# Writing out the 64 routed-head iterations, with the last layer norm inside the last head

**Trace summary.** The page is one execution under the profiler, slowest core; times in us unless marked ns, Lnnn a source line. Parts: engine busy times, 40 slices in busy tenths (PEclk is TensorE's granted clock), DMA queues, the critical chain, the costliest instruction groups (busy, mean ns, idle before and its releaser), DMA issues. The chain is left out here.

```text
span 3278.9 us, 58476 instructions
## 1 busy us (share of the span) xinstructions
PE 3015.6 (92%) x15506; PEld 2295.5 (70%) x15506; DVE 2470.4 (75%) x6552; ACT 1579.5 (48%) x3806; POOL 1498.7 (46%) x2131
## 2 busy tenths in 40 slices
PE   7898888889877489999999999999999999999995
PEld 4555555555443278888888888888888888888884
DVE  4565576666554378888888888888888888888886
ACT  2456656666654234444444444444444444444444
POOL 2223333333332245555455545545555555555556
PEclk8899999999976589999999999999999999999998
DMA  4222212211100130111011010111010101011011
GB/s 120 79 72 63 83 43 74 91 48 58 44 23 23 65 135 26 38 55 39 34 59 36 28 67 26 38 55 39 26 67 26 38 26 68 26 38 58 35 38 64
DMA packets 61582, 169.71 MB, mean 52 GB/s; under 512 B 12433, under 2 KB 26129, under 8 KB 50705
## 3 DMA queue, kind: packets, MB, share of 16 engines
q1 hardware_dynamic: 61456, 168.28, 14.6%
HBM read 132.06 MB, written 35.65 MB: 51 GB/s over the span
## 5 line engine op out<-in xcount | busy, mean ns | idle before, releaser
L1594 PE MATMUL psB<-whl,cT 128*128 128x512 f32 x3120 | 776.9, 397 | 4.4 <-DVE vacc L1476 3.1
L1594 PE MATMUL psB<-whl,xhlB 128*128 128x512 f32 x3072 | 746.4, 392 | 0.5 <-DVE part L1472 0.3
L1594 PEld LDWEIGHTS psB<-whl,cT 128*128 128x128 f32 x3120 | 579.5, 188 | 143.0 <-DVE vacc L1476 8.0
L1594 PEld LDWEIGHTS psB<-whl,xhlB 128*128 128x128 f32 x3072 | 577.9, 188 | 128.8 <-DVE part L1472 1.8
L1404 ACT ACTIVATE weighted<-psB,go 128x256 f32<-128x256 f32 x1040 | 429.7, 470 | 380.3 <-PE psB L1594 361.0
L1358 POOL TENSOR_TENSOR total<-weighted 128x256 f32<-128x256 f32 x260 | 191.6, 737 | 856.3 <-ACT weighted L1404 822.1
L1476 DVE SCALAR_TENSOR_TENSOR vacc<-psB,gs,vacc 128x128 f32<-128x128 f32 x1536 | 435.2, 342 | 46.0 <-PE psB L1594 41.5
L758 DVE TENSOR_REDUCE nmx<-psA 128x1 f32<-128x128 f32 (+3 forms) x512 | 245.9, 485 | 289.3 <-PE psA L1000 285.4
L1358 POOL TENSOR_TENSOR total<-total,weighted 128x256 f32<-128x256 f32 x520 | 400.6, 770 | 72.9 <-ACT weighted L1404 41.4
L1414 ACT ACTIVATE vhl<-vsum 128x128 fp32r<-128x128 f32 x256 | 79.5, 311 | 467.7 <-DVE vsum L1511 467.7
L584 ACT ACTIVATE pT<-psA 128x384 f32<-128x384 f32 (+1 forms) x384 | 200.1, 522 | 164.7 <-PE psA L1022 131.9
(11 more groups left out here) (189 smaller groups left out, 5013.4 us busy)
## 6 DMA issues: line engine op xcount, KB each, us to landing
xhlB<-routed_input SPq DMA_DIRECT2D x65, 1024.0 KB, 4.8
stage<-in_wf SPq DMA_DIRECT2D x8, 2304.0 KB, 9.9
split_heads<-raw SPq DMA_DIRECT2D x30, 512.0 KB, 2.8
q<-split_heads SPq DMA_DIRECT2D x192, 64.0 KB, 2.2
k<-split_heads SPq DMA_DIRECT2D x192, 64.0 KB, 2.3
routed_input<-xhl SPq DMA_DIRECT2D x8, 1024.0 KB, 3.9
x_in<-in_x SPq DMA_DIRECT2D x8, 512.0 KB, 3.9
x<-in_x SPq DMA_DIRECT2D x8, 512.0 KB, 4.5
```

The lines of the kernel that those rows point to most:

```text
L1594: last = mm(out, stationary(s), moving(m), start=(k == 0), stop=(k == n - 1))
```

**Timings so far.**

| What | Before |
|---|---|
| median of 3 runs | 3286.9 us (3277.95 to 3290.91) |
| the profiled execution: its own time, its span | 3280.64 us, 3278.9 us |
| PE busy | 3015.6 us (92%), 15506 matmuls |
| DVE busy | 2470.4 us (75%) |
| ACT busy | 1579.5 us (48%) |
| POOL busy | 1498.7 us (46%) |
| instruction fetches, both queues | 126 packets, 1.42 MB |

**Task.**

```python
H, E, P, K = (8, 8, 128, 2)              # 8 heads, 8 experts a head
gate_v = _get_sel_gate(x, sel_v_w, rs)   # top 2 of 8 per token and head, dense
gate_o = _get_sel_gate(x, sel_o_w, rs)
q = jnp.einsum('bsd,hpd->bhsp', x, q_w.reshape(H, P, D))
k = jnp.einsum('bsd,hpd->bhsp', x, k_w.reshape(H, P, D))
xv = jnp.einsum('bsd,hedp->bshep', x, v_w.reshape(H, E, D, P))
v = jnp.einsum('bshep,bshe->bhsp', xv, gate_v)
att = jax.nn.softmax(jnp.einsum('bhqp,bhkp->bhqk', q, k) * SCALE, axis=-1)
ctx = jnp.einsum('bhqk,bhkp->bqhp', att, v)
weighted = ctx[:, :, :, None, :] * gate_o[..., None]
out = jnp.einsum('bshep,hepd->bsd', weighted, o_w.reshape(H, E, P, D))
...
x = _layernorm(x + out, axis=-1)
```

**Modification.** The loops over heads and batches become Python loops, so every engine has all 64 iterations as its own code, and each wait compares with a constant. The block `last_norm` goes. Its statistics, root and scaling become `norm(batch)` on VectorE, GpSimd and ScalarE, called inside the last head's iterations for batches whose sums are complete, and behind the last outputs for the batches that are left; its tiles hold one batch instead of eight. GpSimd's steps of a batch wait until ScalarE has finished the batch before. SyncE stores a batch between the loads of the last head. The new tiles and semaphores are declared in `routed_heads` and left out here, and so are small edits of the same kind.

```diff
@@ -1304,17 +1320,24 @@
             what = [x for x in TURN if before(x, VCH, OCH) <= c][-1]
             return what[0] == "v", int(what[1]), c - before(what, VCH, OCH)
 
-        def heads(eng, body, last_outputs):
-
-
-            with eng.Fori(0, FH // 2) as hh:
-                for parity in range(2):
-                    h = hh * 2 + parity
-                    first = hh * (2 * B) + parity * B
-                    body(parity, 1 - parity, h, 0, B - 1, first)
-                    with eng.Fori(1, B) as b:
-                        body(parity, parity, h, b, b - 1, first + b)
+        def heads(eng, body, last_outputs, begin={}, inside={}):
+
+
+            for h in range(FH):
+                for b in range(B):
+                    extra = {}
+                    if h == FH - 1 and b == 2:
+                        extra = begin
+                    if h == FH - 1 and b > 2:
+                        extra = {k: (lambda f=f, b=b: f(b)) for k, f in inside.items()}
+                    body(h % 2, (1 - h % 2) if b == 0 else h % 2, h, b, (b - 1) % B, h * B + b, **extra)
             last_outputs(FH * B)
+
+        def b_is_first(b):
+            return b == 0
+
+        def batch_of(tile, batch):
+            return tile[:, batch]
 
         @block.sync
@@ -1328,17 +1351,29 @@
             for b in range(B):
                 sp.dma_start(acc[:, b].rearrange("p t d -> p (t d)"), dram["x3"][b]).then_inc(acc_loaded, 16)
             sp.wait_ge(first_split, len(FIRST))
-            with sp.Fori(0, FH) as h:
+            def next_x(h, b):
+                sp.wait_ge(chunk_ps, h * (B * CHUNKS) + b * CHUNKS + value_chunk(NT - 1, VCH - 1) + 1)
+                sp.dma_start(xhl[:].rearrange("p a k t -> p (a k t)").bitcast(F32),
+                             dram["xs"][(b + 1) % B]).then_inc(x_loaded, 16)
+
+            def store(batch):
+                sp.wait_ge(out_ready, batch + 2)
+                sp.dma_start(dram["out"][batch].rearrange("(t p) d -> p t d", p=P), batch_of(acc, batch)).then_inc(out_stored, 16)
+
+            for h in range(FH):
 
                 sp.wait_ge(w_split, h * B + 1)
-                sp.dma_start(stage[:], dram["wf"][bass.ds((h + 1) % FH, 1)].rearrange("o p n -> p (o n)")).then_inc(w_loaded, 16)
-                with sp.Fori(0, B) as b:
-
-                    sp.wait_ge(chunk_ps, h * (B * CHUNKS) + b * CHUNKS + value_chunk(NT - 1, VCH - 1) + 1)
-                    sp.dma_start(xhl[:].rearrange("p a k t -> p (a k t)").bitcast(F32),
-                                 dram["xs"][bass.ds((b + 1) % B, 1)].rearrange("o p n -> p (o n)")).then_inc(x_loaded, 16)
+                sp.dma_start(stage[:], dram["wf"][(h + 1) % FH]).then_inc(w_loaded, 16)
+                for b in range(B):
+                    next_x(h, b)
+                    if h == FH - 1 and b > 2:
+                        store(b - 3)
+            store(B - 3)
+            store(B - 2)
+            store(B - 1)
             sp.wait_ge(x_loaded, 16 * (FH * B + 1))
             sp.wait_ge(w_loaded, 16 * (FH + 1))
+            sp.wait_ge(out_stored, 16 * B)
 
@@ -1347,7 +1382,25 @@
             pool.sem_inc(added, NT * ADDS)
 
             g.memset(whl[1][:, :, 2 * QW + VW:].bitcast(F32), 0.0).then_inc(zeroed, 1)
+            g.memset(mhalf[:], -0.5).then_inc(norm_const, 1)
+            g.memset(eps[:], LN_EPS).then_inc(norm_const, 1)
+            g.memset(zero[:], 0.0).then_inc(norm_const, 1)
+            pool.wait_ge(norm_const, 3)
+            pool.sem_inc(rstd_ready, 1)
+            pool.sem_inc(out_ready, 1)
+            pool.sem_inc(var_ready, 1)
             pool.wait_ge(acc_loaded, 16 * B)
+
+            def norm(batch):
+                pool.wait_ge(var_ready, batch + 2)
+                pool.wait_ge(out_ready, batch + 1)
+                g.tensor_tensor(out=ve[:], in0=mv[:, :, 1], in1=eps[:], op=ALU.add).then_inc(norm_step, 1)
+                pool.wait_ge(norm_step, batch * 3 + 1)
+                g.tensor_tensor(out=rstd[:], in0=ve[:], in1=mhalf[:], op=ALU.pow).then_inc(norm_step, 1)
+                pool.wait_ge(norm_step, batch * 3 + 2)
+                g.tensor_tensor(out=shift[:], in0=mv[:, :, 0], in1=rstd[:], op=ALU.mult).then_inc(norm_step, 1)
+                pool.wait_ge(norm_step, batch * 3 + 3)
+                g.tensor_tensor(out=shift[:], in0=zero[:], in1=shift[:], op=ALU.subtract).then_inc(rstd_ready, 1)
 
             def outputs(batch, i, last=False):
                 for t in range(NT):
@@ -1362,27 +1415,32 @@
                     pool.wait_ge(added, done + E // 2 - 1)
                     g.tensor_tensor(out=total[:], in0=total[:], in1=part[:, t, 0, :], op=ALU.add).then_inc(added, 1)
                     pool.wait_ge(added, done + E // 2)
-                    if isinstance(batch, int):
-                        dst = acc[:, batch, t, :]
-                    else:
-                        dst = acc[:, bass.ds(batch, 1), t, :].rearrange("p o n -> p (o n)")
+                    dst = acc[:, batch, t, :]
                     g.tensor_tensor(out=dst, in0=dst, in1=total[:], op=ALU.add).then_inc(added, 1)
 
-            def iteration(parity, before, h, b, previous, i):
+            def iteration(parity, before, h, b, previous, i, early=None):
+                if early is not None:
+                    early()
                 pool.wait_ge(w_loaded, h * 16 + 32)
-                if isinstance(b, int):
+                if b_is_first(b):
                     outputs(previous, i)
 
-                cols = slice(0, SLICE) if isinstance(b, int) else bass.ds(b * SLICE, SLICE)
+                cols = slice(b * SLICE, (b + 1) * SLICE)
                 hi = whl[1 - parity][:, 0, cols]
                 g.tensor_copy(hi, stage[:, cols]).then_inc(w_hi, 1)
                 pool.wait_ge(w_hi, i + 1)
                 g.tensor_tensor(out=whl[1 - parity][:, 1, cols], in0=stage[:, cols], in1=hi.bitcast(F32),
                                 op=ALU.subtract).then_inc(w_split, 1)
-                if not isinstance(b, int):
+                if not b_is_first(b):
                     outputs(previous, i)
 
-            heads(pool, iteration, lambda i: outputs(B - 1, i, last=True))
+            def last_outputs(i):
+                norm(B - 3)
+                outputs(B - 1, i, last=True)
+                norm(B - 2)
+                norm(B - 1)
+
+            heads(pool, iteration, last_outputs, inside={"early": lambda b: norm(b - 3)})
 
         @block.scalar
@@ -1433,6 +1491,8 @@
                 exp(0)
                 outputs(1, i)
                 exp(1)
+                if middle is not None:
+                    middle()
                 value_hi(2)
                 probs_hi(0)
                 probs_hi(1)
@@ -1446,11 +1506,22 @@
                 context_hi(0)
                 context_hi(1)
 
+            def norm(batch):
+                act.wait_ge(rstd_ready, batch + 2)
+                for t in range(NT):
+                    tile = batch_of(acc, batch)[:, t, :]
+                    last = a.activation(tile, tile, ACT.Identity, bias=shift[:, t:t + 1], scale=rstd[:, t:t + 1])
+                last.then_inc(out_ready, 1)
+
             def last_outputs(i):
                 for t in range(NT):
                     outputs(t, i, last=True)
-
-            heads(act, iteration, last_outputs)
+                    if t == 0:
+                        norm(B - 3)
+                norm(B - 2)
+                norm(B - 1)
+
+            heads(act, iteration, last_outputs, inside={"middle": lambda b: norm(b - 3)})
 
@@ -1527,9 +1598,8 @@
 
 
                 dve.wait_ge(go_ready, i + 1)
-                batch = slice(b, b + 1) if isinstance(b, int) else bass.ds(b, 1)
                 link(v.tensor_copy(gs[:].rearrange("p c t e -> p (c t e)"),
-                                   gates[:, batch, bass.ds(h, 1)].rearrange("p o a c t e -> p (o a c t e)")))
+                                   gates[:, b, h].rearrange("p c t e -> p (c t e)")))
                 dve.wait_ge(qk_hi, i * 2 + 1)
                 v.scalar_tensor_tensor(out=qhl[:, 1, :], in0=ps[:, PROJ + 1, :], scalar=FFN_SCALE, in1=qhl[:, 0, :].bitcast(F32),
                                        op0=ALU.mult, op1=ALU.subtract).then_inc(qk_lo, 1)
@@ -1570,11 +1642,26 @@
                 v.tensor_tensor(out=go[:], in0=gs[:, 1], in1=rinv[:].unsqueeze(2).to_broadcast([P, NT, E]), op=ALU.mult).then_inc(go_ready, 1)
                 assert step[0] == DVE_STEPS, step[0]
 
+            def norm(batch):
+                dve.wait_ge(added, ((FH - 1) * B + 2 + batch + 1) * (NT * ADDS))
+                dve.wait_ge(var_ready, batch + 1)
+                for t in range(NT):
+                    last = v.bn_stats(out=stats[:, t, :], in_=batch_of(acc, batch)[:, t, :])
+                last.then_inc(stats_ready, 1)
+                dve.wait_ge(rstd_ready, batch + 1)
+                dve.wait_ge(stats_ready, batch + 1)
+                v.memset(pad[:], 0.0)
+                for t in range(NT):
```

(30 more changed lines are left out.)

**Predicted.** The prediction took TensorE's matmul stream to bound the routed heads, and the serial norms to bound the tail. From 3286.9 us it took 9 net for the tail and 13 for constant waits: 3265 us, range 3232 to 3294.

**Outcome.** Run time went down by 0.59%.

The changed kernel takes 3265.88 us (median of 6 runs, 3260.15 to 3272.24); the kernel before took 3284.9 us in the runs beside it (6 runs, 3277.95 to 3290.91). The ratio is 0.9941, 95% interval 0.9925 to 0.9957: 19 us less.

| Part of the profiled execution | Before, us | After, us | Difference |
|---|---|---|---|
| start to the first context product of the heads | 1190.29 | 1189.30 | -1.0 |
| first to last context product, 63 iterations | 2040.64 | 2032.78 | -7.9 |
| last context product to the end | 47.97 | 36.32 | -11.65 |

What follows compares the result with a forecast made beforehand.

Steps and rivals of the forecast that it cites:

- The tail: Behind the last sum, two batches' norms take 11 us in place of eight's 23.3; 3 given back, net 9 us.
- the price of the waits: TensorE's 24 ring waits per iteration in the heads: constant counts give back a quarter of at most 54 us, 13 us.
- The forecast's premise: Routed heads: TensorE, busy 1966.17 of 1970 us, sets the pace; savings on other engines shorten nothing unless its stream gets denser.
- The rival: Heads: code fetched once per iteration stalls TensorE 0.6 us in each of 64, 38 us lost, 3316 us; slower chance 0.15.

Runs made afterwards that it cites:

- run 16: Not a run's label: "last run 16 iterations before" says that the code of ScalarE's and GpSimd's loop bodies had last executed 16 iterations earlier.

**Why the forecast time was right, and one of its two reasons wrong.**

The forecast was 3265 us with a range of 3232 to 3294, and the kernel took 3265.88, 0.59% less than the kernel before. Of the 20.5 us between the profiled executions, 11.65 come from the tail, 7.9 from the heads (three turns of VectorE's loop alone were 6.3), and 1.0 lies ahead of them and is not the change's.

**The tail was right.** The forecast set the norms of two batches behind the last sum, 11 us, against those of eight, 23.3 us, and gave back 3 us for norm work that now runs beside the last iterations and outputs: 9 us net. Measured: 11.4 against 23.3 us, with 0.3 us given back in the last outputs and 0.7 in the last head, so 10.9 net. With the norm put back into its own block, and all else as in the changed kernel, the time from the last context product (softmax times values) to the end was 48.06 us again, against 36.32.

**The step that failed is the price of the waits.** The forecast read the 0.07 us by which the 12 matmuls of an output tile take longer than those of a value tile as the price of two more waits on register counts, made 54 us of it at most, and booked a quarter, 13 us. With constants an output tile takes 2.79 us and a value tile 2.73, as before (2.80 and 2.73). With TensorE, ScalarE and GpSimd written out with constants, and VectorE left in its loops, the kernel took 1.0005 times as long as before (0.9993 to 1.0017). So counts in registers cost TensorE nothing that shows. The 0.07 us is spread over all twelve matmuls of a tile, about 233 ns from one to the next in place of 227, and not gathered at the waits; why these matmuls are slower stays open.

**In its place stood VectorE's loop turn.** Three times in the kernel before, where the outer loop over pairs of heads jumps back to its start, VectorE stood idle for 3.1 us ahead of an instruction that had nothing to wait for, while its code was fetched again, and the iteration took 34.3 to 34.4 us in place of 32.3: 6.3 us. With VectorE alone written out the kernel took 0.9977 of the time before (0.9966 to 0.9987), and 7.0 us less between the first and last context product in the trace. The forecast's premise, that no other engine holds TensorE up while it is busy 1966.17 of 1970 us, left no room for this: a turn made TensorE lose 2.1 us, of which the profile counted only 1.08 as idle.

**That the total came out is partly luck.** The heads gave 8.6 us without the norms' 0.7, where 13 had been booked for another reason, and the tail 10.9 where 9 had been booked: 19.5 in place of 22. And the kernel before, 3286.9 us when the forecast was made, took 3284.9 beside the changed one, so that 2 us of the miss do not show.

**The rival had the mechanism the wrong way round.** It feared that written-out code, fetched once per iteration, would stall TensorE. After the change 160 blocks of code are fetched from 1250 to 3200 us, TensorE does not wait once in that stretch, and VectorE waits without a visible reason once, for 0.2 us. Straight code came without a wait: with VectorE alone written out its queue brought 44 blocks in that stretch, more than the 25 before, and the idle time ahead of its first copy was gone. What waits is a jump back to code that is no longer there. Three lengths of VectorE's loop body show it, with the fetches on the queue that brings VectorE's code, from 1250 to 3200 us:

- Pairs of heads, as in the kernel before, 589 instructions by the trace: three turns of about 2.1 us, 25 fetches.
- Single heads, about 294 instructions: seven turns of 2.0 to 2.3 us, 37 fetches, and 1.002 times the time before (1.001 to 1.003).
- One iteration as the body of both loops, about 150 instructions: seven turns that cost nothing, 2 fetches, and 0.9981 of the time before (0.9967 to 0.9994).

That it is the length that decides, and not how lately the code had run, is not separated on VectorE. On ScalarE and GpSimd bodies of about 276 and 268 instructions, last run 16 iterations before, were not fetched again at their turns.

The Trainium skill's page Advanced Engine Details and Errata, section ISA Cache, gives each engine 32 KB for instructions, 128 KB on TensorE, in two lines of 16 KB or 256 instructions, and calls this configurable per engine. At 64 bytes each (16 KB by 256) the body of 294 would be some 18 KB, an estimate from that page, and would stay if all of the 32 KB served the loop. The runs do not agree: it was fetched again at each of seven turns, and in packets of 8 KB. The 64 bytes fit the trace: with VectorE alone written out, its 89 instructions an iteration took some 42 packets of 8 KB in 60.4 iterations, about 128 instructions a packet. What the page says of TensorE agrees so far as that TensorE's body of about 1424 instructions showed no stall at a turn once VectorE was written out (all intervals 32.25 to 32.37 us). Which part of VectorE's body is pushed out, and by what, and where between 150 and 294 instructions its limit lies, was not tried.

**What to carry to other kernels.**

Writing out a loop paid here not by its constant waits but by the turns that it took away, and nearly all of it on one engine: of the 8.5 us that writing out everything took from the heads, VectorE alone brought 7.0. Look for idle time with the releaser "issue" ahead of the first instruction of a loop body, with packets of code fetched in it; take the price of a turn from how much longer that iteration is (2.1 us here, of 3.1 idle), and multiply it by the turns. Either write out that engine alone, or make its body so short that it stays: one body for all 64 iterations gave nearly the same as 64 bodies (0.9981 and 0.9977). A serial epilogue over batches can go beside the last iterations of engines that have room (here it saved 10.9 us net), and what it can save is read off the timeline behind the last sum.

**What the runs showed of the hardware that was not expected.**

A turn of VectorE's outer loop over about 294 instructions cost 3.1 to 3.4 us of idle VectorE, about 2.1 us of the iteration; over about 150 instructions nothing that the intervals show. ScalarE and GpSimd turned back over about 276 and 268 instructions without a fetch. Waits on register counts in place of constants cost TensorE nothing that shows (1.0005, 0.9993 to 1.0017, with ScalarE and GpSimd written out too). Straight code cost nothing: 64 iterations of it, on all engines, ran at 32.25 us each beside the loads, a little faster than the loops (32.28).
